# Attention scores in four column strips, and a tile in three multiplied by GpSimd

**Profile.** One profiled execution on the slowest core, in us unless ns is written; L12 is line 12 of the kernel. 1 busy time (PEld: TensorE's weight loads), 2 busy tenths in 40 slices (PEclk: granted clock), 3 DMA queues, 4 the chain that ended last, 5 costly groups with the idle time before them and its releaser, 6 DMA issues. The chain is left out here.

```text
span 11670.5 us, 371828 instructions
## 1 busy us (share of the span) xinstructions
PE 11323.6 (97%) x135154; PEld 4566.6 (39%) x135154; DVE 10517.9 (90%) x10586; ACT 10532.2 (90%) x7639; POOL 5865.1 (50%) x3135
## 2 busy tenths in 40 slices
PE   5799999999899999999989999999998999999998
PEld 3333333333333333333333333333333333333334
DVE  7799999999899999999989999999998999999997
ACT  5799999999899999999979999999998999999996
POOL 4355555555355555555535555555554555555553
PEclk9899999999999999999999999999999999999999
DMA  8211111111211111111121111111111111111112
GB/s 268 73 36 34 36 35 35 36 35 35 67 34 36 35 35 36 34 36 36 34 66 34 36 35 35 36 35 35 36 51 50 34 36 36 34 36 36 34 36 85
DMA packets 326818, 531.75 MB, mean 46 GB/s; under 512 B 40015, under 2 KB 282198, under 8 KB 319958
## 3 DMA queue, kind: packets, MB, share of 16 engines
q1 hardware_dynamic: 326750, 530.76, 13.8%
HBM read 437.70 MB, written 92.91 MB: 45 GB/s over the span
## 5 line engine op out<-in xcount | busy, mean ns | idle before, releaser
L749 DVE TENSOR_TENSOR arena<-scores,arena 128x834 f32<-128x834 f32 x10240 | 10052.3, 1022 | 929.6 <-PE scores L677 733.7
L829 POOL TENSOR_TENSOR arena<-arena 128x834 f32<-128x834 f32 x3072 | 5747.5, 1871 | 5532.4 <-ACT arena L806 5532.4
L800 ACT ACTIVATE arena<-arena 128x2502 f32<-128x2502 f32 (+1 forms) x3584 | 7780.3, 2185 | 0.0
L696 PE MATMUL acc<-arena,values 128*9 128x208 f32 (+1 forms) x106496 | 5961.4, 341 | 1.6 <-ACT arena L800 1.6
L677 PE MATMUL scores<-queries,keys 75*128 75x512 bf16 (+1 forms) x26624 | 5918.9, 343 | 6.1 <-ACT arena L762 5.5
L696 PEld LDWEIGHTS acc<-arena,values 128*9 128x9 f32 x106496 | 2281.2, 89 | 3165.1 <-issue 1592.3
L677 PEld LDWEIGHTS scores<-queries,keys 75*128 75x128 bf16 x26624 | 2019.7, 98 | 3508.6 <-issue 1449.1
L806 ACT ACTIVATE arena<-scores 128x834 f32<-128x834 f32 x3072 | 2663.9, 867 | 737.8 <-PE scores L677 737.3
L656 PE MATMUL scores<-ident,nat 128*128 128x128 f32 x384 | 59.9, 326 | 181.3 <-ACT arena L760 93.6
L233 POOL TENSOR_TENSOR arena<-nat,arena 128x1024 bf16<-128x1024 f32 x52 | 110.7, 2130 | 144.3 <-ACT arena L315 144.3
L789 ACT COPY attended_sb<-acc 105x209 f32<-105x209 f32 x512 | 168.0, 328 | 5.8 <-PE acc L696 5.8
(11 more groups left out here) (79 smaller groups left out, 748.8 us busy)
## 6 DMA issues: line engine op xcount, KB each, us to landing
keys<-qk_pieces SPq DMA_DIRECT2D x1536, 156.0 KB
queries<-qk_pieces SPq DMA_DIRECT2D x1536, 39.1 KB
values<-values SPq DMA_DIRECT2D x512, 117.0 KB, 4.9
qk_pieces<-arena SPq DMA_DIRECT2D x13, 3072.0 KB, 15.0
values<-arena SPq DMA_DIRECT2D x26, 1152.0 KB, 7.1
nat<-in_adj SPq DMA_DIRECT2D x16, 1663.5 KB, 17.1
attended<-attended_sb SPq DMA_DIRECT2D x1024, 7.3 KB
attended<-attended_sb SPq DMA_DIRECT2D x1024, 7.3 KB
```

The lines of the kernel that those rows point to most:

```text
L696: last = nc.tensor.matmul(acc[32 * c:32 * c + VC, b, 0:w], values[b][:, t * VC:(t + 1) * VC], e[:, CHS[c]:CHS[c + 1]], start=(k == 0), sto ...
L749: nc.vector.tensor_tensor(xd[:, path.buffer(b, t), :], scores[:, path.slot(t), 0:W], bias[:, t, :], ALU.add).then_inc(biased, 1)
L800: nc.scalar.activation(e, e, ACT.Exp).then_inc(exped, 1)
L829: nc.gpsimd.tensor_tensor(e[:, :], e[:, :], bias[:, t, :], ALU.mult).then_inc(factored, 1)
```

**Starting point.**

| what | before |
|---|---|
| time, median of 3 (us) | 11680.18 |
| lowest and highest (us) | 11669.21, 11687.5 |
| span of the profiled execution (us) | 11670.5 |
| PE busy | 11323.6 us, 97% |
| DVE busy | 10517.9 us, 90% |
| ACT busy | 10532.2 us, 90% |
| POOL busy | 5865.1 us, 50% |
| score matmuls, line 677 | 5918.9 us busy, x26624 |
| weighing matmuls, line 696 | 5961.4 us busy, x106496 |

**Task.**

```python
h = relu(layernorm(x))
q = (h @ Wq.T).reshape(128, 3327, 8)      # k and v likewise
a = einsum('dnh,dmh->dnm', q, k) * 128 ** -0.5
a = softmax(a + adj + adj, axis=2)
out = einsum('dnm,dmh->dnh', a, v).reshape(3327, 1024)
return x + out @ Wo.T
```

**Change tried.** The scores of a key tile are computed by four matmuls of 32 keys each, in the array's column strips 0, 32, 64 and 96, in place of one of 128 keys, for each of the two segments of the queries (512 and 322 columns). Every third tile is of kind "g" (8 of 26), where it was every fourth (6). The buffers are 9 for "d" tiles and 4 for "g" tiles, where they were 11 and 3. In the natural layout of adj the view that is exponentiated ahead for the "g" tiles takes every third tile likewise.

```diff
--- before.py
+++ after.py
@@ -18,6 +18,7 @@
 RT = (W + P - 1) // P
 RLAST = W - (RT - 1) * P
 CH = 4
+QR = P // CH
 CHS = [W * c // CH for c in range(CH + 1)]
 CHW = max(CHS[c + 1] - CHS[c] for c in range(CH))
 VC = H + 1
@@ -32,7 +33,8 @@
 START = 1
 VROW = (NPAD + 1) * VC
 RING = 3
-XD, XG = 11, 3
+XD, XG = 9, 4
+EVERY = 3
 ARENA = max(240 * P, (NT + XD + XG) * W)
 GROUPS = [(4 * k, min(4, NT - 4 * k)) for k in range((NT + 3) // 4)]
 SEGS = [(a, min(BANK, W - a)) for a in range(0, W, BANK)]
@@ -417,7 +419,7 @@
     def __init__(self, name, factored):
         self.name = name
         self.factored = factored
-        self.kind = ["g" if factored and t % 4 == 3 else "d" for t in range(NT)]
+        self.kind = ["g" if factored and t % EVERY == EVERY - 1 else "d" for t in range(NT)]
 
         self.skip = NT - 1
         assert (NT + 1) % SLOTS == 0
@@ -430,7 +432,7 @@
         self.full = self.nd // self.group
 
         self.ahead = 9 if factored else 4
-        assert 2 * self.full % self.ring == 0
+        assert 2 * self.full % self.ring == 0 and 2 * self.ng % XG == 0
         self.groups = [tuple(direct[n:n + self.group]) for n in range(0, self.nd, self.group)]
 
         self.exps = sorted(self.groups + [(t,) for t in range(NT) if self.kind[t] == "g"],
@@ -445,8 +447,7 @@
 
         if self.kind[t] == "g":
 
-            n, full = self.before(t, "g"), self.ng // RING * RING
-            return (b * full + n) % RING if n < full else RING
+            return (b * self.ng + self.before(t, "g")) % XG
         u = [t in group for group in self.groups].index(True)
         place = self.groups[u].index(t)
 
@@ -545,7 +546,7 @@
     CREDIT = NT + START
     HALF = D // 2
 
-    gview = lambda rows, b: nat[b][0:rows, 0:24 * P].rearrange("p (a q c) -> p a q c", q=4, c=P)[:, :, 3, :]
+    gview = lambda rows, b: nat[b][0:rows, 0:24 * P].rearrange("p (a q c) -> p a q c", q=EVERY, c=P)[:, :, EVERY - 1, :]
     rows_of = [P] * (RT - 1) + [RLAST]
     loads_of = [len(range(b, RT, 4)) for b in range(4)]
     NG = len(GROUPS)
@@ -674,8 +675,11 @@
                     else:
                         pe.wait_ge(exped, batches * ne + path.exped_with(holder))
                 for a, w in SEGS:
-                    last = nc.tensor.matmul(scores[:, path.slot(t), a:a + w], keys[b][:, t * P:(t + 1) * P],
-                                            queries[b][:, a:a + w], start=True, stop=True)
+                    for c in range(CH):
+                        last = nc.tensor.matmul(scores[QR * c:QR * (c + 1), path.slot(t), a:a + w],
+                                                keys[b][:, t * P + QR * c:t * P + QR * (c + 1)],
+                                                queries[b][:, a:a + w], start=True, stop=True,
+                                                tile_position=(0, QR * c))
                 last.then_inc(scored, 1)
 
             def weigh(pair, b, k):
```

**Forecast.** TensorE, never idle in attention, was taken as the bound: 19 to 19.8 us a batch after strips, with two 0.5 us waits 20.4, saving 0.8 us over 512 batches, about 410 us: 11,270 us, range 10,850 to 11,720.

**Outcome.** New time over old: 1.0898, so slower.

The changed kernel took 12733.6 us (median of 4, 12729.8 to 12739.4) against 11683.8 us before: 1.0898 times as long, 95% interval 1.0883 to 1.0914. Over 512 batches the 1,050 us are 2.05 us a batch.

A forecast was written before the change was run, and what follows sets the result against it.

The forecast's parts named there:

- The strips: TensorE's attention stage: half to most of 0.12 us per phase change goes, cycle 1.63 to 1.45-1.52 us, 19-19.8 us a batch.
- The way to the other side: Score phase on TensorE bound by weight loading: 0.1 us more per cycle, 670 us, giving 12,350 us; slower had chance 0.16.
- the waits at the shared slot: ScalarE, twice a batch: second of two successive GpSimd tiles waits for its score in the same slot, some 0.5 us each.
- The room that more work for GpSimd was to make: VectorE drops from 20 additions, 20.4 us a batch, to 18, 18.4 us; GpSimd's 8 multiplications take 15 us.
- nearer 19.2: ScalarE's exponentials per batch before the change: 20.5 us by durations, nearer 19.2 us because neighbouring instructions overlap.
- The sum: Attention batch: TensorE's 19 to 19.8 us and two waits of some 0.5 us, taken as 20.4 us, 0.8 us less.

**Why the prediction was wrong.**

The forecast was 11,270 us; it was 12,733.6.

The main cause of the outcome: with every third tile multiplied by GpSimd and three PSUM slots for scores taken in turn, all such tiles, and the last tile of the batch, pass through one slot, and TensorE, which works in order, stands still until ScalarE has read it. With the slots of the tiles changed and nothing else, the changed kernel took 11409.6 us: 1,324 us less.

- **The strips: right, and more than forecast.** It was argued that each change between whole-array scores and strip-wise weighing costs TensorE 0.12 us, and that strips in both would cut a cycle of two score tiles and two weighed ones from 1.63 us to 1.45 to 1.52. It is 1.41 us, and the strips alone took the kernel from 11683.8 to 10790.0 us. That a change of tiling mode "drains the TensorE" is what the Trainium skill says too (TensorEngine Tiling (Array Packing), section Key Properties); the loads that now start 0.14 to 0.17 us ahead of their matmuls, where they started with them, agree with it. No run separates such a drain from another cost of the whole-array matmuls.
- **The way to the other side was the wrong one.** More loads and matmuls were to make a cycle 0.1 us longer, giving 12,350 us. The loads of the 16 score matmuls of a phase take 0.6 us beside a phase of 0.71, and the cycle became shorter. The time came out on that side, and beyond it, for another reason.
- **The step that failed: the waits at the shared slot, "some 0.5 us each", twice a batch.** The mechanism was named: every tile that GpSimd multiplies uses the same slot, and where ScalarE takes two of them one after the other, the second waits for its score. But the term was mis-sized and incomplete. The two waits measured 0.72 us each. A third was missed: tile 25, the last of the batch, goes through VectorE and not through GpSimd, but lies in the same slot behind tile 23, and ScalarE's last group of three tiles needs it. ScalarE exponentiates tile 23 only after the group of three before, so that tile 25's score, its addition and the last group follow in series, a wait of 1.79 us in the batch read. With smaller ones ScalarE idles 3.43 us of a batch of 23.34, where 1 us was reckoned. With ScalarE taking tile 23, and likewise tiles 5 and 14, one group earlier and nothing else changed, that wait went and the kernel took 12031.8 us.
- **The room that more work for GpSimd was to make was not needed.** VectorE was counted at 20 additions of 1.02 us, 20.4 us a batch, as having little room. Back to back they take 0.94 us each, 18.8 us. With the strips alone the bound was ScalarE, busy 198.3 of 200 us. It was put at "nearer 19.2" us a batch, a sum without the copy of the accumulator (0.33 us), and two more tiles for GpSimd only add to it. The part of the change that was to unload VectorE took the kernel from 10790.0 us to 12733.6; of these 1,944 us another choice of slots takes back 1,324, and the rest stays open.
- **The sum.** The forecast added 1 us of waits to TensorE's 19 to 19.8 us a batch. A batch of 23.34 us less ScalarE's 3.43 us of waits is 19.9 us, so what ran between the waits came out near the forecast, though on ScalarE and not on TensorE, whose 13 cycles of 1.41 us are 18.3; the waits did not.

**What to carry to other kernels.**

When work items of several kinds pass through a ring of buffers in turn, compare the period of the kinds with the number of buffers: where they are equal, or the number of buffers divides the period, every item of the slow kind lands in the same buffer, and the buffer's turnaround, not an engine's load, can set the pace. A changed period should be followed through the fixed order of every engine for a whole batch, its ends included, before busy times are added up: here the tile that cost most was the odd one at the end. And when a change has two parts, price each against the bound that the other leaves; relieving VectorE was of no use once ScalarE was full, busy 198.3 of 200 us with the strips alone.

**What was unexpected in the hardware.**

- Four column strips of 75 x 32 weights with 512 and 322 columns of bf16 ran at full rate side by side: 1,668 columns for two tiles are 0.695 us at 2.4 GHz, and the phase took 0.71, with 16 loads within it. With whole-array scores between strip-wise weighings the same work took a cycle of 1.63 us, 0.22 more than the 1.41 with strips in both.
- GpSimd's multiplication of 128 x 834 fp32 takes one of two times, 1.66 or about 1.98 us, and they do not follow how busy the other engines are. The kernel before has them in a fixed turn, one of 1.66 to two of 1.98, as its three "g" buffers are used in turn (mean 1,871 ns). With 9 and 4 buffers all were 1.66, also in the kernel with other slots, where ScalarE is busy 189.8 of 200 us against 187.0 before; with pairs in place of triples, 12 and 4 buffers, all were 1.98 to 2.00. So the time goes with the buffers; no run changed them alone, and why is open.

```profile
5004.04 1.98 POOL L829 TENSOR_TENSOR arena<-arena 128x834 f32<-128x834 f32 x1 [1.29 <-ACT arena L806]
5007.31 1.66 POOL L829 TENSOR_TENSOR arena<-arena 128x834 f32<-128x834 f32 x1 [1.29 <-ACT arena L806]
5010.59 1.98 POOL L829 TENSOR_TENSOR arena<-arena 128x834 f32<-128x834 f32 x1 [1.61 <-ACT arena L806]
```

- VectorE's additions have a mean of 1,022 ns each, but 17 in a row took 16.01 us: records of neighbouring instructions overlap by 0.08 us, as ScalarE's do by 0.1 us (a single tile that starts at 4999.83 and takes 0.87 is followed at 5000.59), so a sum of means puts a bound too high.
